# Two value groups of a pipelined attention step placed before a maximum product

**Trace summary.** One profiled execution on the slowest core, in us unless ns is written; L12 is line 12 of the kernel. 1 busy time (PEld: TensorE's weight loads), 2 busy tenths in 40 slices (PEclk: granted clock), 3 DMA queues, 4 the chain that ended last, 5 costly groups with the idle time before them and its releaser, 6 DMA issues.

```text
span 1739.4 us, 32094 instructions
## 1 busy us (share of the span) xinstructions
PE 1420.5 (82%) x10674; PEld 924.8 (53%) x10708; DVE 1243.0 (71%) x2575; ACT 995.7 (57%) x1800; POOL 447.6 (26%) x751
## 2 busy tenths in 40 slices
PE   3699998699994645599899989996399999599994
PEld 2355554477773311256566556675255554467773
DVE  3678884677777656778878787764478886667777
ACT  2266666388882623355456455562166666388883
POOL 4122222000002060144456455532222222100000
PEclk8699999699997755799899999997599999789998
DMA  5211110112202124321222122212311110021100
GB/s 147 84 46 45 46 46 3 55 45 72 72 25 76 31 73 106 84 57 35 62 73 74 39 62 61 66 42 60 126 32 46 45 46 17 1 98 73 67 30 25
DMA packets 63686, 99.67 MB, mean 57 GB/s; under 512 B 20011, under 2 KB 43507, under 8 KB 61494
## 3 DMA queue, kind: packets, MB, share of 16 engines
q1 hardware_dynamic: 53910, 80.42, 14.8%
q0 software_dynamic: 8192, 16.79, 3.7%
q10 hardware_dynamic: 1456, 0.80, 0.2%
HBM read 73.39 MB, written 10.69 MB: 48 GB/s over the span
## 4 chain that ended last, share of the span: by engine, by line
PE 58%; DVE 12%; ACT 9%; issue 6%; DMA 6%; DVEq 4%; SPq 3%; ACTq 1%; POOL 0%; POOLq 0%
PE twin L967 10%; PE twin L957 6%; PE twin L814 5%; PE twin L1121 5%; PE twin L792 5%; PE twin L759 4%; DMA ffn<-arena 4%; ACT arena L1188 4%; DVEq L1758 3%; PE twin L1149 2%; PE twin L1137 2%; ACT experts L1263 2%; PE twin L1165 2%; PE twin L1102 2%; PE twin L766 1%
## 5 line engine op out<-in xcount | busy, mean ns | idle before, releaser
L1188 ACT ACTIVATE arena<-twin 128x1024 f32<-128x1024 f32 x288 | 294.1, 1024 | 174.7 <-PE twin L792 172.8
L737 POOL DMA_INDIRECT arena<-kv_rows,IDX x256 | 251.5, 982 | 338.9 <-PE twin L1168 218.8
L1444 DVE TENSOR_REDUCE arena<-twin 128x8 f32<-128x1024 f32 (+1 forms) x160 | 195.4, 1225 | 76.5 <-PE twin L759 42.1
L1493 DVE TENSOR_TENSOR experts<-arena,experts 128x512 fp32r<-128x512 f32 x256 | 171.6, 690 | 71.2 <-ACT experts L1263 71.2
L1261 ACT ACTIVATE arena<-twin,bias 128x512 f32<-128x512 f32 x256 | 186.1, 727 | 45.8 <-PE twin L957 45.7
L957 PE MATMUL twin<-experts,experts 128*128 128x512 f32 x768 | 196.7, 403 | 7.4 <-ACT experts L1263 5.2
L759 PE MATMUL twin<-ffn,ffn 64*128 64x128 f32 (+3 forms) x1152 | 154.9, 351 | 49.5 <-DMA arena<-arena 26.6
L1434 DVE TENSOR_REDUCE arena<-twin 128x2 f32<-128x1024 f32 x128 | 153.1, 1222 | 51.1 <-PE twin L759 47.7
L1263 ACT ACTIVATE experts<-twin,bias 128x512 fp32r<-128x512 f32 x256 | 187.3, 732 | 0.0
L967 PE MATMUL twin<-experts,experts 128*128 128x512 f32 x768 | 182.1, 389 | 0.0
L700 POOL TENSOR_SCALAR_AFFINE_SELECT arena<-arena 128x256 f32<-128x256 f32 x256 | 99.6, 407 | 310.3 <-ACT arena L1188 310.3
(11 more groups left out here) (257 smaller groups left out, 2230.3 us busy)
## 6 DMA issues: line engine op xcount, KB each, us to landing
arena<-wt_rows SPq DMA_DIRECT2D x16, 1024.0 KB, 4.7
arena<-in_L_ffn_w SPq DMA_DIRECT2D x32, 256.0 KB, 5.2
ffn<-q_rows SPq DMA_DIRECT2D x64, 128.0 KB
ffn<-k_rows SPq DMA_DIRECT2D x64, 128.0 KB
XT<-idx_rows SPq DMA_DIRECT2D x16, 512.0 KB, 4.7
q_rows<-ffn SPq DMA_DIRECT2D x8, 512.0 KB, 4.9
k_rows<-ffn SPq DMA_DIRECT2D x4, 1024.0 KB, 9.2
arena<-kv_rows,IDX POOLq DMA_INDIRECT x256
```

The source lines that it names most:

```text
L737: pool.indirect_dma_start(G[d % GR][:, g, :], None, kv_rows, bass.IndirectOffsetOnAxis(ap=IDX[:, q, k * GB + g:k * GB + g + 1], axis=0))\
L1188: act.activation(PT[(UNITS * buf + u) % PT_RING].rearrange("p s n -> p (s n)"), twin[2 * u % S_RING][:, :], ACT.Exp, scale=float(HD) ** -0 ...
L1444: dve.tensor_reduce(to, scores.rearrange("p (s t k) -> p s t k", s=2, t=to.shape[2]), AX_X, ALU.max).then_inc(max_done, 1)
L1493: dve.tensor_tensor(H1R[tb % 2][1][:, f, :], H1[tb % 2][:, f, :], H1R[tb % 2][0][:, f, :].bitcast(F32), ALU.subtract)\
```

**Old kernel.**

| what | value |
|---|---|
| median of 3 runs | 1740.71 us (1740.36 to 1743.3) |
| the profiled execution's own time | 1741.59 us |
| its span | 1739.4 us |
| TensorE busy (PE) | 1420.5 us, 82% |
| VectorE busy (DVE) | 1243.0 us, 71% |
| ScalarE busy (ACT) | 995.7 us, 57% |
| TensorE busy from 150 to 180 us (first block's attention) | 28.29 of 30.00 us, granted clock 1.00 |
| VectorE, ScalarE busy in the same stretch | 24.04 us, 19.73 us |
| TensorE busy from 1300 to 1330 us (second block's attention) | 27.99 of 30.00 us, granted clock 1.00 |
| maximum product, line 759 | 1152 matmuls, 154.9 us |
| score unit, line 792 | 960 matmuls, 149.0 us |
| value group, line 814 | 1920 matmuls, 161.0 us |

**Reference program.**

```python
q, k, v = (to_heads(q), to_heads(k), to_heads(v))
scores = jnp.einsum('bhqd,bhkd->bhqk', q, k) / jnp.sqrt(jnp.float32(hd))
causal = jnp.tril(jnp.ones((s, s), bool))
scores = jnp.where(causal, scores, jnp.finfo(scores.dtype).min)
attn = jax.nn.softmax(scores, axis=-1)
o = jnp.einsum('bhqk,bhkd->bhqd', attn, v)
...
x = x + 0.5 * _L0_ffn_ref(_layernorm(x, axis=-1), ...)
x = x + _L0_attn_ref(_layernorm(x, axis=-1), ...)
x = x + 0.5 * _L0_ffn_ref(_layernorm(x, axis=-1), ...)
```

**Modification.** In the second part of each step, the value group 1 is issued between the score unit of unit 5 and the maximum product that followed it, and the value group 2 between the score unit of unit 7 and its maximum product. Before, each stood behind the maximum product. Value group 3 and the rest of the step stay.

```diff
@@ -828,14 +828,14 @@
             two, one = (buf + 2) % RING, (buf + 1) % RING
             for u in range(HALFWAY, UNITS):
                 pe_scores(pe, c, it, buf, u, left)
+                if u == HALFWAY:
+                    pe_values(pe, c, it, buf, 1)
+                if u == HALFWAY + 2:
+                    pe_values(pe, c, it, buf, 2)
                 if left >= 2:
                     pe_next(pe, c, it + 2, two, UNITS * it + u, u - HALFWAY, visit + (buf + 2) // RING)
-                if u == HALFWAY:
-                    pe_values(pe, c, it, buf, 1)
                 if u == HALFWAY + 1 and left >= 1:
                     pe_maxrows(pe, c, it + 1)
-                if u == HALFWAY + 2:
-                    pe_values(pe, c, it, buf, 2)
                 if u == HALFWAY + 3:
                     pe_values(pe, c, it, buf, 3)
```

**Forecast.** The prediction took nearly full TensorE and a ring of three score buffers to bound the attention steps; 0.37 us lost and gained cancel, 28 x 0.02 = 0.6 us may slip: 1741.3 us, no measurable change, range 1736.5 to 1746.

**Effect.** New time over old: 1.0033, so close to no change.

The changed kernel is slower: 1747.69 us median of 42 runs (1742.37 to 1755.35) against 1741.35 us for the kernel before (42 runs, 1735.39 to 1747.2). The ratio is 1.0033 with a 95% interval of 1.0024 to 1.0041, that is 4.2 to 7.1 us of 1741 us. The profiled execution of the changed kernel happened to take 1741.46 us (span 1739.3 us), as short as the one of before. So the whole span tells nothing here, and the attention steps have to be compared.

A forecast was written before the change was run, and what follows sets the result against it.

The forecast's parts named there:

- the balance at the end of each step: Full attention steps: 0.37 us lost and regained, last score unit 156.4 against 156.34; 0.02 to 0.05 us per step may slip.
- which wait would grow: Score unit at 154.23 waits for VectorE's reduction over the delayed product, ending about 154.6 not 154.2; slips about 0.37 us.
- The 0.37 us lost at one wait are thus what is gained at the other.: Score unit's 0.37 us slip is regained at the next product, which waited until 154.90 for an exponential; value group 2 precedes it.
- a loss under 0.1 us mostly vanishes: Next step's first score unit, 158.21, is held by maximum rows whose DMA lands at 158.09, hiding losses under 0.1 us.
- one step taken for all: Attention: timings of one step, value group delaying the product from 151.82 to about 152.85, applied to 28 full steps.
- The rival that came near: VectorE's 1.23 us reductions 0.15 us late per step, to next step's third score unit: 4.2 us, 1745 us; slower outcome 0.25.

The follow-up runs named there:

- the repeats: Changed kernel and kernel before, both run once more unaltered: 1746.42 us (ratio 1.0032) and 1743.22 us (0.9998 against itself); kernel before timed beside them 1741.58 us.

**Why the prediction was wrong.**

The forecast was no change, 1741.3 us with a range up to 1746; measured were 1747.69 us, slower by 0.33% (0.24 to 0.41%). The step that failed is the balance at the end of each step: the prediction let the loss at one wait be gained back at the next, and let the rest vanish behind a DMA. In the runs a rest of 0.07 us in the early steps and 0.16 us in the later ones went through.

**The main cause.** Value group 1, put in front of the maximum product of unit 5, makes that product 1.1 us later. VectorE cannot begin its 1.23 us reduction over it before, and the score unit of unit 7, which waits for that reduction, now waits 0.69 us in every full step. Before, it waited 0.2 to 0.6 us in the early steps and not at all in the later ones. The loss in the 28 steps is 2.9 to 3.1 us of the 4.2 to 7.1 us measured. The cause is shown twice. With value group 1 moved alone the kernel took 1746.6 us against 1740.65 us (ratio 1.0025, 1.0008 to 1.0041), and its steps took as long as with both moved; with value group 2 moved alone they were 1.3 us shorter in all than before. With both groups moved and only that reduction cut to half of its columns the kernel took 1739.75 us, the wait fell to 0.15 us and the 28 steps from 408.6 to 402.7 us (405.7 us before). The same shorter reduction in the kernel before changed nothing (1740.62 us against 1740.65 us).

**Right: which wait would grow.** The prediction named the score unit of unit 7 and its wait for the reduction. It put the slip of that score unit, in a step at 150 us, at 0.37 us; it was 0.50 us. It had the delayed product begin at 152.85 and end at 153.35; it began at 152.93 and ended at 153.45, and the reduction of 1.24 us and two gaps of 0.02 to 0.04 us came on top. The Trainium skill, in Perfetto Trace Analysis, section Optimization Strategy, says to find the gaps on the engine that is to be made faster, and the semaphore and instruction that each of them waits for. In this trace that search finds the wait: between 81 and 260 us the weight loads of score units waited 12.3 us for this reduction's line, 24 times and at most 0.7 us, against 2.6 us and 8 times before. Of the 24, 13 are the wait of the score unit of unit 7.

**Wrong: "The 0.37 us lost at one wait are thus what is gained at the other."** The other wait is that of the next maximum product, which stood behind this score unit and waited until 154.90 for an exponential. That wait did vanish, but it gave back less than was lost. From the score unit of unit 7 to the exponential of the last unit it took 2.74 us before (154.23 to 156.97) and 2.31 us after, a gain of 0.43 us for a loss of 0.50 us. The difference is the 0.07 us by which every early step is longer. The kernel before shows the same limit by itself: in the step at 136 us its score unit of unit 7 came 4.20 us after value group 0 (3.74 us in the step at 150 us), yet value group 4 came only 0.02 us later. So a slip of some 0.45 us costs nearly nothing, and the change goes just beyond it, to 4.24 us. Nor is it the second group's move that gives the 0.43 us back, as the prediction had it: with group 2 left in its old place the exponential of the last unit came 2.32 us after the score unit.

**Wrong: "a loss under 0.1 us mostly vanishes".** The prediction's own sum had the last score unit 0.06 us late (156.4 against 156.34) and counted it as nothing. That rested on the next step's first score unit being held by a DMA. It is, but it is not the last thing that is held. Value group 4 waits for GpSimd's cut of the last exponential; in the kernel before the cut ended at 158.88 (158.12 + 0.76) and the group began at 158.94, so there was no slack for any delay of that exponential. In the changed kernel the cut ended at 158.99 and the group began at 159.03. The 0.07 us went straight through it, 14.60 to 14.67 us. The prediction had not looked at this wait, which stood in the timeline as 0.20 us of idle weight loading.

**Wrong: one step taken for all.** The row timings came from one step at 150 us. The later steps of each attention are shorter, 14.28 us, with other waits. There the score unit of unit 7 did not wait at all before and slipped by 0.59 us (3.66 us after value group 0 before, 4.25 us after). The gain behind it was again 0.44 us, and each step grew by 0.16 us, more than twice the early ones. Of the 2.9 us of both attentions about two thirds come from these 12 of the 28 steps.

**The rival that came near, in part by luck.** As the way to be slower the prediction gave 0.15 us per step in 28 steps, 1745 us, by VectorE's reductions running late up to the next step's third score unit. The start of this mechanism is the measured one, the reduction over the delayed product, and the average was 2.9 / 28 = 0.10 us. Its path is not: in the step at 150 us the next step's third score unit came 9.82 us after value group 0 before and 9.78 us after, so VectorE had caught up there. What went on was the late exponential of the last unit, through its cut and value group 4.

**What stays open.** The steps explain 2.9 to 3.1 us, by two pairs of traces. Both timed comparisons give more, 4.2 to 7.1 us and (1.002 to 1.0044) 3.5 to 7.7 us. In all five timings of a changed order the difference of the medians exceeds the difference of the steps: by 3.5 and 1.7 us in the two with both groups moved, 2.9 us with group 1 alone, 4.1 us with group 2 alone and 2.2 us with both and the short reduction. With the old order and the short reduction the excess is -0.1 us, and the kernel before timed against itself differs by 1.6 us. So there may be a cost outside the steps that comes with every changed order, or it may be chance. The spans outside the steps scatter by up to 9 us from trace to trace, so the traces do not show where it lies. The granted clock may be part of it. Its mean over the timed runs is 0.8905 and 0.8918 with both groups moved, 0.8910, 0.8894 and 0.8890 in the other three of a changed order, against 0.8914 and 0.8913 for the kernel before (timed beside the single moves and beside the repeats), and within its 35 runs beside the single moves a clock lower by 0.001 goes with about 1.1 us. By that estimate it would be 1 us in the first comparison and nothing in the second. No run tests it.

**What to carry to other kernels.**

When work is moved on a full engine, the amount of its work does not change, but every result behind it is moved in time; so follow each of them to its consumer and back, and compare the slack at the last point where the chains meet, not at the first. Here 0.50 us were lost and 0.43 us gained, and the 0.07 us left over met a value group without slack. An engine with 71% of busy time can still hold the path: what counts was that its 1.23 us reduction had to fit between one product and the use of its buffer two units later. And take the rows of several steps, early and late, before multiplying by their number: the wait that was 0.19 us in the step that was read was anything from nothing to 0.63 us in the others.

**What was not expected of the hardware.**

A score unit directly behind a maximum product is done earlier than one directly behind a value group. With group 1 moved, the score unit of unit 6 starts 0.05 us later in the step (2.71 us after value group 0 before, 2.76 us after), yet its exponential starts 0.06 us earlier (153.82 - 150.49 = 3.33 us, 153.78 - 150.51 = 3.27 us). The weight load rows show why it can be: behind the product this score unit has its weight load at 153.04, 0.23 us before its matmuls at 153.27 (and the last score unit at 156.31 and 156.54), while behind a value group load and matmul start together (153.20 and 153.20 in the kernel before). The Trainium skill, in TensorE: Matmul & The Clock Gate, section Architectural detail: the array is 16× 32×32, not 1× 128×128, says that TensorE can pull weight loads ahead of matmuls in flight; the trace agrees for product to score unit, and shows no such lead from value group to score unit. This small gain may also be what is seen in the kernel with both groups moved and the short reduction: there the first score unit of the next step, held by the DMA, starts 7.66 us after value group 0 and not 7.72 us, and the steps are 0.04 to 0.09 us shorter than before. That the earlier weight load is the reason was argued from the rows and not tested by a run.
